# The order of the clustering prelude, and GpSimd's constants behind the norms

### What does this kernel compute?

```python
def _L1_attn_ref(x, W_q, W_k, W_v, W_o, R):     # B, S, H, DK, C, TOP = 2, 512, 16, 8, 25, 32
    q, k, v = (heads(W_q), heads(W_k), heads(W_v))
    hsh = (jnp.einsum('bhsd,de->bhse', q, R) > 0).astype(x.dtype)     # 16 hash bits a token and head
    # k-means by L1 distance, 10 iterations, started from 25 evenly spaced tokens
    labels = jax.vmap(lambda dd: _kmeans_l1(dd, C, KM_ITERS))(hsh.reshape(b * h, s, HASH_BITS))
    ...
x = x + _L0_attn_ref(_layernorm(x), ...)
x = x + _L0_xattn_ref(ctx_1024, _layernorm(x))
x = x + _L0_ffn_ref(_layernorm(x), ...)
x = x + _L1_attn_ref(_layernorm(x), L1_attn_W_q, L1_attn_W_k, L1_attn_W_v, L1_attn_W_o, L1_attn_R)
x = x + _L1_xattn_ref(ctx_1024, _layernorm(x), ...)
x = x + _L1_ffn_ref(_layernorm(x), ...)
```

### Which lines change?

Every stage's GpSimd program waits, after its power, until the norm's tokens are scaled. In the clustering stage the bit rows are turned behind the hash transposes (in bank 7), the centroids are copied ahead of the comparisons, the pick stands before the sixth comparison matmul and the table's sum before the last two comparisons; the comparisons ring over three banks in place of four. GpSimd's splitting of q and k waits for all comparisons, where it waited for the centroids. An unused small operation (the signs) goes.

```diff
@@ rstd_gpsimd
     pool.tensor_tensor(m.rstd[:, :], m.rstd[:, :], m.minus_half[:, :], ALU.pow).then_inc(m.sem("rstd_ready"), 1)
+    pool.wait_ge(m.sem("normed"), m.rstds)
@@ clus_gpsimd
-    pool.wait_ge(m.sem("means_centroids"), 1)
+    pool.wait_ge(m.sem("clus_code_read"), 2 * PAIRS)
     pool.wait_ge(m.sem("clus_projected_read"), 4)
@@ clus_tensor
+CODE_BANKS = (0, 2, 3)
...
     turn_tokens(pe, m, (0, 1))
-    pe.wait_ge(s("clus_pool_done"), CONSTANTS)
-    rows = A["bit_row"].rearrange("p (m c) -> p m c", m=5)
-    for k in range(5):
-        ins = pe.matmul(bank[2][:, k:k + 1], rows[0:1, k, :], m.ones[0:1, 0:1], start=True, stop=True)
-    ins.then_inc(s("clus_bits"), 1)
     pe.wait_ge(s("clus_loaded"), 16 * 4)
...
     ins.then_inc(s("clus_hash_turned"), 1)
+    pe.wait_ge(s("clus_pool_done"), CONSTANTS)
+    rows = A["bit_row"].rearrange("p (m c) -> p m c", m=5)
+    for k in range(5):
+        ins = pe.matmul(bank[7][:, k:k + 1], rows[0:1, k, :], m.ones[0:1, 0:1], start=True, stop=True)
+    ins.then_inc(s("clus_bits"), 1)
     code_w = A["code_w"].bitcast(BF16)
     pe.wait_ge(s("clus_vector_done"), CODE_READY)
     for pair in range(PAIRS):
         for half in range(2):
             n = 2 * pair + half
-            if n >= 4:
-                pe.wait_ge(s("clus_code_read"), n - 3)
-            pe.matmul(bank[n % 4], code_w[...], hashT[...],
+            if n >= 3:
+                pe.wait_ge(s("clus_code_read"), n - 2)
+            if n == 5:
+                pe.wait_ge(s("clus_pool_done"), PICKS_READY)
+                means_pick(pe, m, Pass(None, 0))
+            pe.matmul(bank[CODE_BANKS[n % 3]], code_w[...], hashT[...],
                       start=True, stop=True).then_inc(s("clus_coded"), 1)
-    pe.wait_ge(s("clus_code_read"), 4 * 4)
+    pe.wait_ge(s("clus_code_read"), 2 * PAIRS)
     pe.wait_ge(s("clus_hash_tokens"), 2)
-    pe.wait_ge(s("clus_pool_done"), PICKS_READY)
-    means_pick(pe, m, Pass(None, 0))
     means_distances(pe, m, Pass(None, 0), 0)
@@ clus_scalar
+    means_both(act, m, Pass(None, 0))
     act.wait_ge(s("clus_hash_turned"), 1)
...
-    means_both(act, m, Pass(None, 0))
@@ clus_vector
-    dve.wait_ge(s("clus_bits"), 1)
     dve.wait_ge(s("clus_pool_done"), CONSTANTS)
-    own(dve.tensor_copy(A["bits"], bank[2][:, 0:5]))
     dve.sem_inc(s("clus_vector_done"), 1)
-    own(dve.tensor_scalar(A["sign"], A["bits"][:, 0:4], -2.0, 1.0, ALU.mult, ALU.add))
...
     dve.wait_ge(s("clus_hash_ready"), 4)
-    code = ...
-    for n in range(2 * PAIRS):
-        dve.wait_ge(s("clus_coded"), n + 1)
-        dve.tensor_scalar(code[...], bank[n % 4], A["bits"][:, 4:5], None, ALU.is_equal).then_inc(s("clus_code_read"), 1)
-    dve.wait_ge(s("clus_code_read"), 2 * PAIRS)
     for c, t in enumerate(START):
         ins = dve.tensor_copy(cent[:, :, :, c:c + 1], tokens[:, :, :, t:t + 1])
     ins.then_inc(s("means_centroids"), 1)
-    means_table(dve, own, m, Pass(None, 0))
+    dve.wait_ge(s("clus_bits"), 1)
+    own(dve.tensor_copy(A["bits"], bank[7][:, 0:5]))
+    code = ...
+    for n in range(2 * PAIRS):
+        if n == 2 * PAIRS - 2:
+            means_table(dve, own, m, Pass(None, 0))
+        dve.wait_ge(s("clus_coded"), n + 1)
+        dve.tensor_scalar(code[...], bank[CODE_BANKS[n % 3]], A["bits"][:, 4:5], None, ALU.is_equal).then_inc(s("clus_code_read"), 1)
+    dve.wait_ge(s("clus_code_read"), 2 * PAIRS)
     means_pass_vector(dve, own, m, Pass(None, 0))
```

More of the change, by code:

```diff
@@ L1084 @@
            ("dist", 2 * H * CL), ("floor", 2 * H * CL), ("restart", H * CL), ("pref", 2 * HG * MARKS), ("first", 2 * HG * MARKS), ("cent", B * HG * CL),
-           ("sum_cnt", 2 * HG * CL), ("bit_row", 5 * P), ("bits", 5), ("sign", 4), ("own_lane", 8),
+           ("sum_cnt", 2 * HG * CL), ("bit_row", 5 * P), ("bits", 5), ("own_lane", 8),
            ("half", 2), ("rot", HG * P), ("r_rep", HASH)]
@@ L1231, in clus_tensor @@
             n = 2 * pair + half
-            if n >= 4:
-                pe.wait_ge(s("clus_code_read"), n - 3)
-            pe.matmul(bank[n % 4], code_w[:, (pair % 4) * P:(pair % 4 + 1) * P], hashT[:, pair // 4, half * N:(half + 1) * N],
+            if n >= 3:
[3 more added lines that the diff above has]
+                means_pick(pe, m, Pass(None, 0))
+            pe.matmul(bank[CODE_BANKS[n % 3]], code_w[:, (pair % 4) * P:(pair % 4 + 1) * P], hashT[:, pair // 4, half * N:(half + 1) * N],
                       start=True, stop=True).then_inc(s("clus_coded"), 1)
-    pe.wait_ge(s("clus_code_read"), 4 * 4)
+    pe.wait_ge(s("clus_code_read"), 2 * PAIRS)
     pe.wait_ge(s("clus_hash_tokens"), 2)
-    pe.wait_ge(s("clus_pool_done"), PICKS_READY)
-    means_pick(pe, m, Pass(None, 0))
     means_distances(pe, m, Pass(None, 0), 0)
@@ L1537, in clus_vector @@
     dve.wait_ge(s("clus_hash_ready"), 4)
-    code = A["code"].rearrange("p (pair t) -> p pair t", pair=PAIRS)
-    for n in range(2 * PAIRS):
-        dve.wait_ge(s("clus_coded"), n + 1)
-        dve.tensor_scalar(code[:, n // 2, (n % 2) * N:(n % 2 + 1) * N], bank[n % 4], A["bits"][:, 4:5], None, ALU.is_equal
-                          ).then_inc(s("clus_code_read"), 1)
-    dve.wait_ge(s("clus_code_read"), 2 * PAIRS)
     cent = A["cent"].rearrange("p (b hg c) -> p hg b c", hg=HG, b=B)
@@ L1549, in clus_vector @@
     ins.then_inc(s("means_centroids"), 1)
-    means_table(dve, own, m, Pass(None, 0))
+    dve.wait_ge(s("clus_bits"), 1)
+    own(dve.tensor_copy(A["bits"], bank[7][:, 0:5]))
+    code = A["code"].rearrange("p (pair t) -> p pair t", pair=PAIRS)
+    for n in range(2 * PAIRS):
+        if n == 2 * PAIRS - 2:
+            means_table(dve, own, m, Pass(None, 0))
+        dve.wait_ge(s("clus_coded"), n + 1)
+        dve.tensor_scalar(code[:, n // 2, (n % 2) * N:(n % 2 + 1) * N], bank[CODE_BANKS[n % 3]], A["bits"][:, 4:5], None, ALU.is_equal
+                          ).then_inc(s("clus_code_read"), 1)
+    dve.wait_ge(s("clus_code_read"), 2 * PAIRS)
     means_pass_vector(dve, own, m, Pass(None, 0))
```

### What did one profiled run look like?

The page is one execution under the profiler, slowest core; times in us unless marked ns, Lnnn a source line. Parts: engine busy times, 40 slices in busy tenths (PEclk is TensorE's granted clock), DMA queues, the critical chain, the costliest instruction groups (busy, mean ns, idle before and its releaser), DMA issues.

```text
span 1256.1 us, 16422 instructions
## 1 busy us (share of the span) xinstructions
PE 845.0 (67%) x5686; PEld 532.4 (42%) x5699; DVE 864.4 (69%) x2126; ACT 425.3 (34%) x910; POOL 145.6 (12%) x185
## 2 busy tenths in 40 slices
PE   5700836003253678787887766899879999996887
PEld 3400324001222378777777634222234555553555
DVE  4899965875673498999999989788454454543322
ACT  3400003000031233434444344277735455553122
POOL 6000320000007370000000010000010000000363
PEclk9955887555555778999999865699989999998889
DMA  4000002010000031000000142000072000000120
GB/s 134 1 0 0 0 4 23 6 26 15 1 0 1 1 84 18 0 0 0 0 0 0 14 70 63 8 10 7 7 222 36 1 1 1 1 1 1 28 61 12
DMA packets 37392, 26.94 MB, mean 21 GB/s; under 512 B 13353, under 2 KB 33257, under 8 KB 37165
## 3 DMA queue, kind: packets, MB, share of 16 engines
q1 hardware_dynamic: 36124, 24.73, 9.0%
q0 software_dynamic: 1216, 1.59, 0.5%
HBM read 17.55 MB, written 5.73 MB: 19 GB/s over the span
## 4 chain that ended last, share of the span: by engine, by line
PE 41%; DVE 38%; issue 8%; ACT 8%; POOL 3%; DMA 2%; POOLq 0%; DVEq 0%; ACTq 0%; another core or an unknown queue 0%; SPq 0%
PE banks L2157 5%; PE banks L1299 4%; DVE arena L1433 4%; DVE arena L1423 3%; PE banks L2189 2%; PE banks L1790 2%; DVE arena L471 2%; DVE arena L775 2%; PE banks L2486 2%; PE banks L1279 2%; PE banks L1717 2%; PE banks L2199 2%; PE banks L1773 2%; ACT arena L2220 2%; DVE arena L774 1%
## 5 line engine op out<-in xcount | busy, mean ns | idle before, releaser
L1299 PE MATMUL banks<-arena 128*128 128x100 f32 x1408 | 183.0, 289 | 21.3 <-ACT arena L1388 21.3
L1299 PEld LDWEIGHTS banks<-arena 128*128 128x128 f32 x1408 | 172.1, 202 | 25.7 <-ACT arena L1388 13.2
L2286 DVE TENSOR_REDUCE arena<-banks 128x1 f32<-128x589 f32 x64 | 49.4, 772 | 101.7 <-PE banks L2158 101.7
L1433 DVE TENSOR_TENSOR_SCAN arena<-arena 128x400 f32<-128x400 f32 x88 | 89.5, 1017 | 3.0
L1966 DVE TENSOR_REDUCE arena<-banks 128x2 f32<-128x1024 f32 x64 | 75.6, 1221 | 16.8 <-PE banks L1717 16.8
L119 POOL TENSOR_TENSOR rstd<-rstd,minus_half 128x8 f32<-128x8 f32 x6 | 9.9, 1653 | 627.1 <-DVE rstd L106 295.9
L1905 ACT ACTIVATE arena<-banks 128x512 f32<-128x512 f32 x128 | 67.1, 603 | 24.7 <-PE banks L1773 18.0
L1348 ACT ACTIVATE arena<-banks 128x400 f32<-128x400 f32 x88 | 44.4, 504 | 84.6 <-PE banks L1299 84.1
L2157 PE MATMUL banks<-arena 128*128 128x512 f32 x128 | 67.2, 607 | 5.9 <-ACT arena L2220 5.9
L2247 ACT ACTIVATE arena<-banks,arena 128x589 f32<-128x589 f32 x64 | 48.1, 752 | 63.5 <-DVE arena L2287 61.4
L2220 ACT ACTIVATE arena<-banks 128x512 f32<-128x512 f32 (+1 forms) x102 | 59.8, 589 | 25.7 <-PE banks L2134 13.9
(11 more groups left out here) (492 smaller groups left out, 1780.9 us busy)
## 6 DMA issues: line engine op xcount, KB each, us to landing
w_m<-in_L_ffn_W_dram SPq DMA_DIRECT2D x2, 2048.0 KB, 11.4
arena<-in_L_ffn_W_dram SPq DMA_DIRECT2D x8, 256.0 KB, 6.0
clus_parts<-arena SPq DMA_DIRECT2D x1, 1536.0 KB, 5.2
w_m<-clus_parts SPq DMA_DIRECT2D x12, 128.0 KB
arena<-clus_parts SPq DMA_DIRECT2D x12, 128.0 KB
w_xWkv<-in_L_xattn_Wkv_dram SPq DMA_DIRECT2D x1, 1024.0 KB
arena<-w_m SPq DMA_DIRECT2D x2, 512.0 KB
arena<-moe_sorted SPq DMA_DIRECT2D x1, 967.5 KB, 5.7
```

Source lines behind the costliest of these rows:

```text
L1299: ins = pe.matmul(out[:, four * 4 * CL:(four + 1) * 4 * CL], code[:, 2 * four + late, t], spread[:, p.b, 2 * four + late, :], start=True, ...
L1433: dve.tensor_tensor_scan(floor[:, g % 2], A["restart"], dist[:, g % 2], 0.0, ALU.add, ALU.min).then_inc(s("means_floor"), 1)
L2286: own(dve.tensor_reduce(A["max"][:, u:u + 1], flat[u % 2], AX.X, ALU.max))
```

### How fast was the old version?

| | before |
|---|---|
| time, median of 3 runs | 1258.14 us (1255.28 to 1258.21) |
| the profiled execution's own time | 1258.62 us |
| its span in the trace | 1256.1 us |
| busy: TensorE, VectorE, ScalarE, GpSimd | 845.0, 864.4, 425.3, 145.6 us |
| clustering norm's scaling starts | 383.86 us |
| clustering: GpSimd's first constants | 383.77 to 400.08 us |
| clustering: GpSimd's second pick table ends | 411.27 us |
| first distances of k-means start | 437.15 us |

### What did the forecast say?

A chain of waits, not any engine's throughput, was taken to set the first distances in the clustering prelude. About 12.5 us there, 2.4 in alignment and 1 in the first stage made about 16 us: 1242 us, range 1235 to 1250.

### Did it help?

Faster: a run takes 1.1% less time than it did.

The changed kernel takes 1242.89 us (median of 4 runs, 1242.25 to 1244.36) against 1257.31 us before (median of 4 runs; the 1258.14 above is that of the first three); the ratio is 0.9894, with a 95% interval of 0.9874 to 0.9914. The profiled execution took 1242.86 us.

The account below looks back on a forecast made before the run.

Parts of the forecast that it names:

- Hash products 10.5 us earlier: Clustering prelude: projections no longer wait for GpSimd's constants, so hash products start at 402.5 instead of 413.10, about 10.5 us earlier.
- bit columns 1.5: Clustering prelude: bit columns, now between hash and codes, take back about 1.5 us of the gain.
- low clock 2: Clustering prelude: hash products running at the low clock after an idle TensorE take back 2 us.
- 1.3 us of standing comparisons: Clustering prelude: comparisons stand while the pick waits for GpSimd's second table, taking back 1.3 us.
- 7 of the 7.54 us behind the comparisons saved: Between last comparison and first distances: some 7 of 7.54 us go, since the table is made beside the comparisons.
- The prelude's whole sum: Clustering prelude: earlier hash products, less three losses, plus the time saved behind the comparisons, give about 12.5 us.
- the way to a slower kernel: GpSimd's copies and splits beside first passes slow VectorE, later constants delay stages: over 16 us, about 1262 us; slower 0.03.
- The norm: Norm without GpSimd's fills beside it: 2.4 us more in alignment, 1 us in the first stage; clustering already in the sum.

### Why was the prediction right, and where its sum was not?

The forecast was 1242 us, in a range of 1235 to 1250; 1242.89 was measured. The main cause is the one forecast: TensorE no longer waits for GpSimd's constants before it projects, which moved the hash products 10.52 us forward within the stage. With the new order alone and no wait for the norm the kernel took 1245.49 us against 1257.32: 11.8 of the 14.4 us; in its trace 8.9 us are there at the first new centroids of k-means. The rest is the wait for the norm (GpSimd holds its constants back until the tokens are scaled): 2.3 and 2.8 us in the first and the alignment stage, less some 2.5 that it costs in clustering. (Stage time below is counted from the start of the norm's power on GpSimd in the clustering stage.)

- **Hash products 10.5 us earlier: right.** They start at 20.39 us of stage time, 30.91 before. The reason held too: they still wait for the constants, through VectorE's signal.
- **3.5 us taken back between hash products and comparisons (bit columns 1.5, low clock 2): right in sum.** 9.56 us where there were 5.88, so 3.7. The bit columns took 1.27 us. The low clock is seen: 6.07 us for the hash products behind 4.04 us of idle TensorE, at a mean granted clock of 0.64; 3.70 us at 1.00 in the run without the wait in clustering, where the idle time is 0.69.
- **1.3 us of standing comparisons, because the pick waits for GpSimd's second table: size right, reason wrong.** VectorE stood for 1.23 us, but the table was ready at 408.62 us and the pick began at 409.14; it was the pick itself, 2.03 us of TensorE between two comparisons.
- **7 of the 7.54 us behind the comparisons saved: right at the first distances, and no further.** The last comparison now ends 0.38 us ahead of the first distances; from first comparison to first distances 18.17 us became 12.61. The prelude's whole sum, put at 12.5 us (its terms add up to 12.7), was 12.40.
- **That the 12.5 us reach the end: wrong, and the step that failed.** GpSimd's clash with the first passes was named only as the way to a slower kernel, and entered the sum with nothing. It cost 6.2 us: from first distances to first new centroids 33.2 us, 27.0 before. GpSimd starts its splitting of q and k when the comparisons end (before: when the centroids behind them are copied); the first distances followed 5.6 us behind that start and now 0.3, so they moved forward against it by 5.2 us. So the splitting now runs beside more of VectorE's first pass (2.8 us, most of it one operation that took 2.32 us and not 0.57), and the fill behind the splitting came to lie on VectorE's centroid chain (3.4 us, most of it a 0.19 us operation that took 3.36); the copies behind the fill held that chain up as long in the kernel before. With the fill and copies moved ahead of the splitting that stretch took 26.0 us and the kernel 1237.14. With the work beside the comparisons put behind them again the first centroids came at 75.01 us of stage time against 75.74: up to that point this half of the change brought nothing.
- **The norm: right in the alignment stage, too small in the first; in clustering a net cost, which the forecast did not spell out.** The alignment stage gave 2.80 us for 2.4, the first stage 2.28 for 1. In clustering the forecast had the wait in its sum, with constants that start 2.3 us later (2.29 measured) and delay the hash products, which wait for them. That the stage would be faster without the wait it did not say: without it there the first distances came 2.84 us earlier and the stage ended 2.49 earlier; the kernel took 1240.75 us.
- **Why the total still fits.** The missing 6.2 us are made up, in the profiled execution, by 1.3 and 0.4 us more from the norm and by about 4 us that the change doesn't explain: 0.8 between the first centroids and the end of k-means, 2.1 in the rest of clustering (these go with TensorE's clock, see the end) and 1.3 in the last stage. Those last two stretches took from 195.1 to 199.5 us and from 100.1 to 102.5 us among the eight kernels traced, which do the same work there, so the close fit is partly luck.

### What carries over to other kernels?

When a chain is pulled forward, look at what stays where it is: helper work on another engine then falls beside other operations, can hold them up, and can give half of the gain back, as here 6.2 of 12.4 us. Put such helper work beside operations that don't notice it (here: the comparisons, which read PSUM and took 6.02 us for nine with GpSimd's fill and copies beside them or without), and not beside chains of small ones that read SBUF. A wait that speeds up one operation by holding another engine back pays only where nothing waits for that engine's later results.

### What was not expected of the hardware?

A single 128x50 TENSOR_SCALAR of 0.19 us waited 3.2 us for one GpSimd fill, while a scan and a mark (a two-input comparison), both of eight times its size, ran beside the same fill at full speed (0.99 and 0.57 us).

The rest of clustering behind k-means took 198.4 us before and 196.35 after, though the change doesn't touch it; with the wait for the norm alone it took 196.3, and with the fill moved ahead 198.3. The granted clock shows the difference, in windows that start 80 us behind k-means, before and then after (TensorE, weight loads, VectorE, ScalarE, GpSimd busy; PEclk, DMA share, GB/s):

```profile
804.46:814.46 10.00, 8.23 (x25) 2.69 (x26) 9.00 (x9) 3.85 (x8) 0.00 (x0) 0.66 0.04 10
```

```profile
792.35:802.35 10.00, 7.70 (x37) 2.01 (x36) 9.79 (x15) 4.93 (x9) 0.00 (x0) 1.00 0.04 11
```

TensorE had the full clock over these 10 us in one execution and not in the other. In the eight traces the two go together: with a granted clock of 1.00 in that window the work behind k-means took 195.1 to 196.35 us (five traces), with 0.66 to 0.70 it took 198.3 to 199.5 (three). What sets the moment of its rise is open; on this kernel 2 us between two executions can be no more than that.
